# Four-layer graph network on one core: sort queue of 32 tiles freed by one signal of GpSimd, layer 1 in another order, layer 3's VectorE loop in bodies of eight groups

**Profile.** One profiled execution on the slowest core, in us unless ns is written; L12 is line 12 of the kernel. 1 busy time (PEld: TensorE's weight loads), 2 busy tenths in 40 slices (PEclk: granted clock), 3 DMA queues, 4 the chain that ended last, 5 costly groups with the idle time before them and its releaser, 6 DMA issues. The chain is left out here.

```text
span 7731.6 us, 161873 instructions
## 1 busy us (share of the span) xinstructions
PE 6100.4 (79%) x36928; PEld 4311.6 (56%) x36929; DVE 5658.4 (73%) x21265; ACT 3813.5 (49%) x11776; POOL 4993.9 (65%) x4761
## 2 busy tenths in 40 slices
PE   5666766667456999588888886876999989899996
PEld 2232333223244666466666664776888867676775
DVE  7887887878576999577777775443566669888885
ACT  3444444444204666466666664222566645554553
POOL 4777777777627888476666664776666645444452
PEclk9889888988758999788888887999999989999998
DMA  7000000000006988687888884886899956555553
GB/s 266 29 1 1 1 1 1 1 1 1 6 1 180 271 271 270 189 212 211 215 213 213 211 216 126 238 233 191 240 255 254 254 162 173 151 153 153 153 161 101
DMA packets 694270, 1155.06 MB, mean 149 GB/s; under 512 B 144186, under 2 KB 376986, under 8 KB 694068
## 3 DMA queue, kind: packets, MB, share of 16 engines
q1 hardware_dynamic: 535060, 883.12, 39.3%
q0 software_dynamic: 159008, 269.75, 14.6%
HBM read 758.93 MB, written 393.94 MB: 149 GB/s over the span
## 5 line engine op out<-in xcount | busy, mean ns | idle before, releaser
L406 PE MATMUL ps_rank<-hotw,before_r 128*128 128x448 bf16 x1568 | 630.9, 402 | 569.7 <-DVE hotw L335 567.6
L440 POOL DMA_INDIRECT edges_dst<-carry_r,idx x784 | 768.2, 980 | 324.4 <-issue 224.9
L893 POOL TENSOR_TENSOR l_rstd<-l_rstd,pow 112x4 f32<-112x4 f32 x336 | 427.8, 1273 | 810.1 <-DVE l_rstd L888 803.4
L440 POOL DMA_INDIRECT edges_src<-carry_r,idx x784 | 769.4, 981 | 238.9 <-issue 221.0
L346 DVE CUSTOM_DVE_ANT_0 junk<-hotw,ps_rank 128x448 f32<-128x448 bf16 x1568 | 900.6, 609 | 0.0
L406 PEld LDWEIGHTS ps_rank<-hotw,before_r 128*128 128x128 bf16 x1568 | 166.9, 106 | 929.7 <-DVE hotw L335 821.9
L904 ACT ACTIVATE l_new<-l_res,l_shift,l_rstd 112x128 f32<-112x128 f32 x1344 | 553.6, 493 | 217.7 <-DVE l_shift L898 216.1
L406 PE MATMUL ps_rank<-hotw,after_r 128*128 128x448 bf16 x1564 | 617.1, 395 | 27.2 <-DVE pos L346 24.0
L406 PE MATMUL ps_rank<-hotw,every_r 128*128 128x448 bf16 x1566 | 613.1, 392 | 0.0
L927 POOL DMA_INDIRECT l_rows_in<-heads_rows,l_idx_in x448 | 515.8, 1151 | 133.0 <-issue 126.8
L927 POOL DMA_INDIRECT l_rows_in<-own_rows,l_idx_in x448 | 474.3, 1059 | 170.0 <-issue 148.7
(11 more groups left out here) (426 smaller groups left out, 18681.2 us busy)
## 6 DMA issues: line engine op xcount, KB each, us to landing
state_rows<-l_state SPq DMA_DIRECT2D x112, 469.0 KB, 4.1
heads_rows<-l2b_heads SPq DMA_DIRECT2D x112, 455.0 KB
l_late<-late_dst SPq DMA_DIRECT2D x224, 224.0 KB
x_rows<-l_new SPq DMA_DIRECT2D x224, 224.0 KB, 2.4
own_rows<-l_tab SPq DMA_DIRECT2D x112, 448.0 KB
other_rows<-l_tab SPq DMA_DIRECT2D x112, 448.0 KB
l_other<-other_rows SPq DMA_DIRECT2D x112, 448.0 KB, 6.8
l_own<-own_rows SPq DMA_DIRECT2D x112, 448.0 KB, 8.6
```

What stands on the lines that cost most here:

```text
L406: add = lambda part, at: pe.matmul(ps_rank[k][c % 2][:, 0:NW], part[:, at % M, :], hotw[:, at % M, k, :], start=False, stop=True, skip_gro ...
L440: pool.indirect_dma_start(dram["edges"][k], bass.IndirectOffsetOnAxis(ap=idx[:, r, k:k + 1], axis=0), carry[:, r, k, :], None, bounds_chec ...
L893: pool.tensor_tensor(self.rstd[:, b, :], self.rstd[:, b, :], self.t["pow"][0:W, 0:G], ALU.pow).then_inc(self.rstd_ready, 1)
```

**Old kernel.**

| | before |
|---|---|
| time, median of 3 | 7729.07 us (7725.92 to 7730.43) |
| profiled execution: time, span | 7733.29 us, 7731.6 us |
| granted TensorE clock, mean | 0.895 |
| PE busy | 6100.4 us (79%) |
| DVE busy | 5658.4 us (73%) |
| POOL busy | 4993.9 us (65%) |
| ACT busy | 3813.5 us (49%) |
| mean DMA rate | 149 GB/s |

**Task.**

```python
edge_index = jnp.stack([src, dst])
x = _layernorm(x + _L0_gnn_ref(x, src, dst, ...))          # sum over neighbours, one product, relu
x = _layernorm(x + _L1_gnn_ref(x, edge_index, ...))        # edge scores, two directed means, a gate
x = _layernorm(x + _L2_gnn_ref(x, edge_index, ...))        # two SAGE convolutions
x = _layernorm(x + _L3_gnn_ref(x, edge_index, ...))        # attention with 4 heads of 64, then a product
...
# layer 1, the part that the change reorders
edge_input = jnp.concatenate([x_src, x_dst], axis=-1)
h_e = jax.nn.relu(edge_input @ w_e1 + b_e1)
edge_score = jax.nn.sigmoid((h_e @ w_e2 + b_e2)[:, 0])
h_in = jax.ops.segment_sum((x_src @ w_s2d + b_s2d) * edge_score[:, None], dst, num_segments=num_nodes) / in_deg
h_out = jax.ops.segment_sum((x_dst @ w_d2s + b_d2s) * edge_score[:, None], src, num_segments=num_nodes) / out_deg
h_g = jax.nn.relu(jnp.concatenate([h_in, h_out], axis=-1) @ w_g1 + b_g1)
g = jax.nn.sigmoid(h_g @ w_g2 + b_g2)
return g * h_in + (1.0 - g) * h_out + x
```

**Change tried.**

- Sort: the ring of scatter slots grows from 16 to 32 tiles. GpSimd now waits for the scatters of two batches (of eight tiles) ago before it begins a batch, and adds 1 to one semaphore, `freed`; ScalarE and VectorE wait for that alone. ScalarE copies eight tiles with one instruction. ScalarE's and GpSimd's loop bodies grow to 32 tiles; VectorE's has 16 tiles in an inner loop of two turns. TensorE's part is as before.
- Layer 1: the same stages with the same lags stand in another order on VectorE, ScalarE and TensorE.
- Layer 3: VectorE's loop has one body of eight groups in place of four groups in an inner loop. The class `Octet` and `octets` become `Round` and `rounds` with a size as an argument.

```diff
@@ -20,6 +20,8 @@
 HR = HF + HEADS
 ST = HF + 3 * HEADS
 RING = 16
+QUEUE = 32
+BATCH = 8
 NRING = 4
 LONG = 8
 LATE = 2
...
@@ -84,6 +86,57 @@
         for lag, f in stages:
             if lo <= s - lag < hi:
                 f(full, s - lag - full * ring)
+
+
+class Round:
+
+
+    def __init__(self, i, size, half=None):
+        self.i, self.size, self.half = i, size, half
+
+    def count(self, c, ring):
+        return self.i * (self.size // ring) + (0 if self.half is None else self.half * (self.size // 2 // ring)) + c // ring
+
+    def place(self, c):
+        x, step = c % self.size, self.size // 2
+        if self.half is None:
+            return x
+        if isinstance(self.half, int):
+            return (x + self.half * step) % self.size
+        return self.half * step + x if x < step else self.half * -step + x
+
+
+def rounds(eng, stages, lo, hi, size, halves=False):
+    longest = max(lag for lag, _ in stages)
+    head = -(-(longest + size) // size) * size
+    body = size // 2 if halves else size
+
+    def run(i, u):
+        for lag, f in stages:
+            f(i, u - lag)
+    for s in range(lo, min(lo + head, hi)):
+        for lag, f in stages:
+            if s - lag >= lo:
+                f(Round(s // size, size, s % size // body if halves else None), s % body - lag)
+    first = (lo + head) // size
+    full = max(first, (hi - 1) // size)
+    if full > first:
+        with eng.Fori(first, full) as i:
+            if halves:
+                with eng.Fori(0, 2) as half:
+                    for u in range(body):
+                        run(Round(i, size, half), u)
+            else:
+                for u in range(body):
+                    run(Round(i, size), u)
+    for s in range(min(full * size, hi), hi + longest):
+        for lag, f in stages:
+            if lo <= s - lag < hi:
+                f(Round(full, size), s - lag - full * size)
+
+
+def slots(place, n):
+    return slice(place, place + n) if isinstance(place, int) else bass.ds(place, n)
 
 
 def fix(i, c, ring):
...
@@ -273,8 +328,8 @@
     seen = sb("seen", [P, 2, 2, 8], FP32)
     none = sb("none", [P, 8], FP32)
     move = sb("move", [P, 8, 2], FP32)
-    idx = sb("idx", [P, RING, 2], I32)
-    carry = sb("carry_r", [P, RING, 2, 2], I32)
+    idx = sb("idx", [P, QUEUE, 2], I32)
+    carry = sb("carry_r", [P, QUEUE, 2, 2], I32)
     zeros = sb("zeros_w", [P, max(NW, P)], BF16)
...
@@ -306,18 +361,20 @@
         @block.scalar
         def _(act):
             def mask(i, c):
-                wait(act, used, fix(i, c, RING) - M + 3)
-                keep = t["other_edge"][:, bass.ds(fix(i, c, RING), 1)]
+                wait(act, used, i.count(c, 1) - M + 3)
+                keep = t["other_edge"][:, bass.ds(i.count(c, 1), 1)]
                 act.activation(before[:, c % M, :], t["before"][:, :], ACT.Copy, scale=keep).then_inc(masks, 1)
                 act.activation(after[:, c % M, :], t["after"][:, :], ACT.Copy, scale=keep).then_inc(masks, 1)
                 act.activation(every[:, c % M, :], t["ones"][:, :], ACT.Copy, scale=keep).then_inc(masks, 1)
 
             def carry_on(i, c):
-                wait(act, sent[c % RING], (i + c // RING) * 32)
-                act.activation(carry[:, c % RING, :, :].rearrange("p k v -> p (k v)"),
-                               t["carry"][:, bass.ds(fix(i, c, RING), 1), :, :].rearrange("p o k v -> p (o k v)"),
-                               ACT.Copy).then_inc(carried, 1)
-            steps(act, [(0, mask), (10, carry_on)], 0, NT, RING)
+                if c % BATCH:
+                    return
+                r = c % QUEUE
+                wait(act, freed, i.count(c, BATCH) - QUEUED + 1)
+                act.activation(carry[:, r:r + BATCH, :, :].rearrange("p t k v -> p (t k v)"),
+                               t["carry"][:, bass.ds(i.count(c, 1), BATCH), :, :].rearrange("p t k v -> p (t k v)"), ACT.Copy).then_inc(carried, 1)
+            rounds(act, [(0, mask), (10, carry_on)], 0, NT, QUEUE)
 
         @block.vector
         def _(dve):
...
@@ -380,10 +437,9 @@
                 dve.wait_ge(achain, b * 5 + 5)
                 dve.tensor_tensor(move[:, :, :], move[:, :, :], flags, ALU.mult).then_inc(moved, 1)
                 dve.wait_ge(moved, b + 1)
-                for j in range(8):
-                    wait(dve, sent[half * 8 + j], (i + c // RING) * 32)
-                dve.tensor_tensor(idx[:, half * 8:half * 8 + 8, :], move[:, :, :], adr[:, half, :, :], ALU.add).then_inc(place, 1)
-            steps(dve, [(2, read_rank), (3, find_late), (FIND, address), (0, one_hot)], 0, NT, RING)
+                wait(dve, freed, b - QUEUED + 1)
+                dve.tensor_tensor(idx[:, slots(i.place(c - 7), 8), :], move[:, :, :], adr[:, half, :, :], ALU.add).then_inc(place, 1)
+            rounds(dve, [(2, read_rank), (3, find_late), (FIND, address), (0, one_hot)], 0, NT, QUEUE, halves=True)
             dve.wait_ge(counted, 1)
             dve.tensor_copy(t["n_self"][:, :], ps_node[:, 0:NW]).then_inc(node_sb, 1)
             dve.tensor_copy(late_f[:, :], ps_late[0][0:1, 16:18]).then_inc(node_sb, 1)
...
@@ -432,16 +488,19 @@
         @block.gpsimd
         def _(pool):
             def send(i, c):
-                tile, r = fix(i, c, RING), c % RING
-                if c % 8 == 0:
-                    wait_then_step(pool, place, i * 2 + c // 8 + 1, step)
-                wait_then_step(pool, carried, tile + 1, step)
+                r, b = c % QUEUE, i.count(c, BATCH)
+                if c % BATCH == 0:
+                    if not isinstance(b, int) or b >= 2:
+                        pool.wait_ge(sent[r // BATCH - 2], (i.count(c - 2 * BATCH, QUEUE) + 1) * SENT)
+                        pool.sem_inc(freed, 1)
+                    wait_then_step(pool, place, b + 1, step)
+                    wait_then_step(pool, carried, b + 1, step)
                 for k in range(2):
                     pool.indirect_dma_start(dram["edges"][k], bass.IndirectOffsetOnAxis(ap=idx[:, r, k:k + 1], axis=0),
-                                            carry[:, r, k, :], None, bounds_check=z.entries - 1, oob_is_err=False).then_inc(sent[r], 16)
-            steps(pool, [(12, send)], 0, NT, RING)
-            for r in range(RING):
-                pool.wait_ge(sent[r], 32 * (NT // RING))
+                                            carry[:, r, k, :], None, bounds_check=z.entries - 1, oob_is_err=False).then_inc(sent[r // BATCH], 16)
+            rounds(pool, [(12, send)], 0, NT, QUEUE)
+            for q in range(QUEUED):
+                wait(pool, sent[q], SENT * len(range(q, NT // BATCH, QUEUED)))
     ctx.close()
     sems.close()
 
...
+    return i.count(c, 1) if isinstance(i, Round) else i * NRING + c
 
 
 def uses(i, c, ring):
-    return i.count(c, ring) if isinstance(i, Octet) else i * (NRING // ring) + c // ring
+    return i.count(c, ring) if isinstance(i, Round) else i * (NRING // ring) + c // ring
 
 
 def slot(i, c, ring):
-    if ring == LONG:
-        p = i.place(c)
-        return slice(p, p + 1) if isinstance(p, int) else bass.ds(p, 1)
-    return slice(c % ring, c % ring + 1)
+    return slots(i.place(c), 1)
 
 
 def group_rows(table):
...
@@ -1220,8 +1227,8 @@
                 ins.then_inc(resid, 1)
                 dve.wait_ge(resid, g + 1)
                 norm.statistics(dve, i, c, res[:, c % 4, :, :])
-            steps(dve, [(4, weigh), (8, lambda i, c: norm.shifts(dve, i, c)), (3, lambda i, c: edge_dots(i, c, 0)),
-                        (3, lambda i, c: edge_dots(i, c, 1)), (1, place), (5, difference), (3, own_part), (7, mix)], 0, z.ng, NRING)
+            steps(dve, [(4, weigh), (7, mix), (3, lambda i, c: edge_dots(i, c, 0)), (3, lambda i, c: edge_dots(i, c, 1)),
+                        (8, lambda i, c: norm.shifts(dve, i, c)), (3, own_part), (5, difference), (1, place)], 0, z.ng, NRING)
 
         @block.scalar
         def _(act):
...
@@ -1286,9 +1293,9 @@
                 for k in range(2):
                     wait(act, summed, (g - 4 + 1) * 2)
                     act.activation(gathers[k].idx[:, c % 4, :], t["ends"][:, k, bass.ds(g * G, G)], ACT.Copy).then_inc(gathers[k].listed, 1)
-            steps(act, [(3, own_scores), (5, lambda i, c: copy_h(i, c, 0)), (5, lambda i, c: copy_h(i, c, 1)), (4, lambda i, c: means(i, c, 0)),
-                        (3, sigmoid), (4, lambda i, c: means(i, c, 1)), (2, copy_turned), (8, normalize), (7, sigmoid_gate), (6, relu_gate),
-                        (0, list_edges)], 0, z.ng, NRING)
+            steps(act, [(5, lambda i, c: copy_h(i, c, 0)), (7, sigmoid_gate), (3, own_scores), (5, lambda i, c: copy_h(i, c, 1)),
+                        (4, lambda i, c: means(i, c, 0)), (3, sigmoid), (4, lambda i, c: means(i, c, 1)), (2, copy_turned), (8, normalize),
+                        (6, relu_gate), (0, list_edges)], 0, z.ng, NRING)
 
         @block.tensor
         def _(pe):
...
@@ -1345,9 +1352,9 @@
                 for w in range(G):
```

(47 more changed lines are left out.)

**After the run.** The edit saved 0.66% of the run time.

| | before | after |
|---|---|---|
| time, median of 4 | 7727.49 us (7723.1 to 7730.43) | 7679.23 us (7665.31 to 7681.68) |
| ratio, 95% interval | | 0.9934 (0.9917 to 0.9952) |
| span of the profiled execution | 7731.6 us | 7679.9 us |

A forecast was written before the change was run, and what follows sets the result against it. Stages run one after another: layer 1 held by the gate wait, then GpSimd; layer 3 bound by VectorE, the sort by GpSimd. 7729 - 112 (layer 1) - 15 (layer 3), sort 0, gives about 7600 us, range 7520 to 7690.

The forecast's parts named there:

- The term for layer 3: Layer 3, bound by VectorE: the short inner jump goes, -15 us for all 112 groups, anything from -80 to +50.
- the long pause at the outer turn: Layer 3, VectorE: one long pause per eight groups, where the outer loop turns, was expected to stay.
- The term for layer 1: Layer 1: the new order hides the gate's sigmoid under other matmuls, 1.0 us per group, -112 us.
- the next limit: Layer 1: GpSimd waits only 1.5 us per group for VectorE, so at most 165 us can be gained.
- the floor of 12.1 us: Layer 1: GpSimd keeps a group from falling below about 12.1 us, against 13.56 us before.
- The sort: Sort, bound by GpSimd: a deeper queue feeds an engine that is never starved, 0 us.
- The rival forecast: Sort: GpSimd's 32-tile body or VectorE's nested loop adds 7 us pauses, +150 us, about 7750 us; chance of slower 0.07.

**Why the prediction was right about the direction and wrong about the size.**

The forecast was 7600 us, 129 us less: 112 from layer 1, where the wait for the gate would vanish, 15 from layer 3, 0 from the sort, and the rest rounding. Measured were 48 us less, and all of it from layer 3. That the direction came out right was in part luck: the term that was to bring nearly everything brought nothing, and the small one came out at more than three times its size.

**The main cause of the gain is VectorE's loop in layer 3: the pause for fetching instructions at its turn got shorter, and so did its steps.** VectorE bounds layer 3. Layer 3 went from 1318.1 to 1264.1 us, -54.0 us of a total of -51.7 in the profiled executions. Its nested loop paused for 7 to 10 us at each outer turn, every eight groups. At one turn in the kernel before, the trace has two branches, the first instruction behind them 6.2 us later, and a second wait of 2.4 us one instruction on. With the change there is one wait, and the pause is about 5 us. A round of eight groups fell from 101.2 to 95.7 us in the mean: 2.9 of these 5.5 us are idle time at the turn (69.4 to 43.3 us over nine turns), 1.9 lie in the six groups away from it (68.4 to 66.5 us together), and the rest in the groups next to it.

That fetched instructions cause the pause, and that the place of the loop decides, was shown by 48 idle instructions ahead of layer 3 in the kernel before: no part of the change, and the time fell from 7726.67 to 7646.35 us, with layer 3 at 1233.4 us. The queue of instructions moved 42 packets between 6590 and 7420 us in the kernel before, three of them at each outer turn, and none with the idle instructions. The Trainium skill, page "Runtime: NRT & Kernel Launch", section "Instruction fetch mechanics", says that a taken branch to a target outside of the current two pages forces a fetch before execution goes on; the trace agrees, with packets at the turns that pause and none at those that don't. How long a pause gets, 4 to 10 us here, the number of packets doesn't tell: the changed kernel moved 51 in the same stretch and paused less.

**How much of it is the whole body.** Put into the kernel before by itself, the whole body took the time from 7726.67 to 7690.76 us and layer 3 from 1318.1 to 1284.7 (-33 us). About 8 of these are idle time at the turns (69.4 to 61.6 us); more comes from shorter steps: away from the turns a group takes 11.0 to 11.4 us in place of 11.2 to 11.9. VectorE has 463 instructions per eight groups in place of 518, since the slots need no register arithmetic, which is the likely reason; no run isolates it. The other 20 us of layer 3 came with the different place of the same loop, whose idle time at the turns was 61.6 us there and 43.3 in the changed kernel. But in its new place the old nested loop has no long pause at all: the changed kernel with it put back took 7653.81 us, some 25 us less than with the whole body (7679.23). The change shortened a pause that the old nested loop, in the same new place, would not have had.

**The term for layer 3** was mis-sized: -15 us forecast, -54 measured. Its failed step was that the long pause at the outer turn would stay as it was; from the branch to the next operation it fell from about 8.0 to 5.3 us (nine turns, 71.7 to 48.1 us together), because it hangs on where the loop lies. The shorter steps had no term at all.

**The term for layer 1 failed** (-112 us forecast, +2 measured from its first gather to the next layer's). That the wait for the gate would go was right: 2.5 us per group of TensorE vanished. The failed step was the next limit: the floor of 12.1 us per group that GpSimd's work sets took its gathers at the 1.06 us that they had in the old order. With the new order the gathers of own_rows take up to 3.63 us, 1.52 us in the mean. The new order puts own part, difference, one-hot and weighing in a row on VectorE, eight operations with both inputs in SBUF and back to back; a gather that began during the second of the two of difference ended only after 3.58 us, 0.8 us behind the last of weighing. The 205 us that the longer gathers cost fill GpSimd's slack and hold the group at 13.6 us (1507.1/111).

This was shown by taking the gaps back: with four waits of VectorE for its own last operation, ahead of the two of one-hot and the two of weighing, these gathers fell to 0.99 us in the mean, and the kernel took 7491.83 us, 187 less, though nothing was left out or moved. With the old order the same waits left layer 1 at 1486.3 us (the kernel at 7655.93), since the wait for the gate holds the group there. And with the old order alone put back the kernel took 7672.16 us. Order and free gathers are both needed, and the change had one of the two. The floor of 12.1 us was, with the gaps in place, even a little too high: 111 groups took 1315.8 us from first to last gather, 11.9 us each.

The Trainium skill, page "SBUF — State Buffer", section "Who interferes with whom", says that a VectorE instruction with two SBUF inputs contends with a GpSimd instruction that reads SBUF. The runs agree, if the gather's reading of its indices is that read, which was not measured apart. The section "SBUF: two separate sides" of that page has the pair locked for one whole instruction; here a gather stayed out over four queued operations in a row, and waits between them let it in. But not every chain does this: one gather earlier the chain let a gather through after 1.54 us, and in the kernel before, under six such operations back to back, gathers took 1.20 and 0.96 us. All 109 gathers above 2 us lie under one-hot and weighing right behind each other, and end 0.8 us behind the last weighing. What makes these hold a gather out where the others don't stays open.

**The sort** was right at 0 us: in 700 to 2000 us GpSimd waited for no other engine before, and its scatters take 2012.9 us before and 2013.1 after. The rival forecast had VectorE's nested loop, or GpSimd's longer body, bring pauses of some 7 us into each turn of the sort, +150 us. VectorE's came, 31 of up to 4.9 us in 1300 us, but VectorE is ahead of GpSimd and they cost nothing. GpSimd's body of 32 tiles got none.

**What to carry to other kernels.**

Where an engine with a loop is the bound, look for a pause at each turn with "issue" as its releaser and for packets in the instruction queue; a few idle instructions ahead of the loop tell whether its place is the cause, and any edit ahead of it can shift it. Before a floor is taken from another engine's busy time, ask whether the new order changes the durations themselves: GpSimd's indirect transfers stretched from 1.06 to 1.52 us in the mean when VectorE's operations on two SBUF tensors stood in another order, and waits between four of those operations were worth 187 us. When a large wait vanishes and the time stays, compare the mean durations on the engine that now waits for no other.

**What the runs showed of the hardware that was not expected.**

- 48 idle instructions of VectorE, without any other change, took 80 us (1.0%) off the kernel.
- A gather of GpSimd that takes 0.95 us alone takes up to 3.63 us under VectorE's one-hot and weighing operations back to back, and 1.1 us where VectorE waits for its own last operation between them. Under other chains of two-input operations (difference and own part) it took 0.96 to 1.54 us.
- A pause of fetching at the turn of layer 3's loop is 4 to 10 us; the same nested loop without a fetch turns in 1 us or less.
